# Scores of an attention stage in two 64-row halves, with the turned mask applied by a GpSimd select on the exponentials

### What is the reference?

```python
h = _layernorm(x, ln_w, ln_b)
...
qkv = h @ attn_w
q, k, v = jnp.split(qkv, 3, axis=-1)
...
scores = jnp.einsum('bqhd,bkhd->bhqk', q, k) / jnp.sqrt(jnp.float32(D))
causal = jnp.tril(jnp.ones((T, T), dtype=bool))
scores = jnp.where(causal, scores, jnp.float32(-1e+30))
p = jax.nn.softmax(scores, axis=-1)
y = jnp.einsum('bhqk,bkhd->bqhd', p, v).reshape(B, T, C)
return y @ proj_w
```

### What does the change do?

The heads are split into two halves. Heads 0 to 7 lie in rows 0 to 49 of the stacks and heads 8 to 15 in rows 64 to 113 (48 rows of parts and two for the maximum), so a lane holds half as many columns, and each part is loaded by two DMAs of half the size; the maximum rows are four DMAs instead of two. A score matmul works on 48 or 50 rows of one half, and in program order a score of one half alternates with a turned score of the other. The mask matmuls of the turned scores go; instead GpSimd sets the exponentials above the diagonal to zero with an affine select. The exponentials get four buffers (two before), and the product with the values runs two groups behind the scores, not one. The constant rows in the key stack are set with the fill of the whole stack, and `W_down` gets memory of its own.

```diff
-MAX_ROW = 96
+HALF = P // 2
+SROWS = 6 * D
+TROWS = SROWS + 2
+HP = H // 2
...
-GROUPS = ((0, 0, 4), (0, 4, 4), (1, 0, 8), (0, 8, 4), (0, 12, 4), (1, 8, 8))
+GROUPS = ((0, (0, 2), 2), (0, (2, 0), 2), (1, (0, 0), 4), (0, (4, 6), 2), (0, (6, 4), 2), (1, (4, 4), 4))
+ONES_TWICE = 1.0 + 16256 / 2 ** 23
 NG = len(GROUPS)
+PTS = 4
...
-                        sp.dma_start(
-                            dst[D * k:D * (k + 1), u, :, :],
-                            qk_dram[n, part, :, ds(b * T, T)].rearrange("(h d) t -> d h t", d=D),
-                        ).then_inc(s_ldst.sems[u], 16)
+                        for r in range(2):
+                            sp.dma_start(
+                                dst[HALF * r + D * k:HALF * r + D * (k + 1), u, :, :],
+                                qk_dram[n, part, HALF * r:HALF * (r + 1), ds(b * T, T)]
+                                .rearrange("(h d) t -> d h t", d=D),
+                            ).then_inc(s_ldst.sems[u], 16)
...
-                    sp.dma_start(QS[MAX_ROW + r:MAX_ROW + r + 1, u, :, :], mp[:, u, r, :])\
-                      .then_inc(s_mrow.sems[u], 16)
+                    for k in range(2):
+                        row_ = HALF * r + SROWS + k
+                        sp.dma_start(QS[row_:row_ + 1, u, :, :], mp[HP * r:HP * (r + 1), u, k, :])\
+                          .then_inc(s_mrow.sems[u], 16)
...
+            def cut_future(b, u, g):
+
+                kb, _, nh = GROUPS[g]
+                pool.wait_ge(s_exp.sem, s_exp.done(b, g + 1))
+                part = Pt[:, (NG * u + g) % PTS, :].rearrange("p (h t) -> p h t", h=2 * nh)[:, :, 0:P]
+                pool.affine_select(part, part, pattern=[[0, 2 * nh], [1, P]], compare_op=ALU.is_ge, fill=zero,
+                                   base=0, channel_multiplier=-1).then_inc(s_cut.sem, 1)
+
+            zero = pool.to_reg(0.0)
+
+            def attend(s, at, live):
+                for g in range(NG):
+                    if live(2):
+                        cut_future(at(2)[0], at(2)[1], g)
+                    if g == 2 and live(1):
+                        spread_values(*at(1))
+
+            run_steps(pool, B, attend, 2, loop=False)
...
+            def take_outputs(b, half):
+
+                act.wait_ge(s_pv.sem, s_pv.done(b, 3 * half + 3))
+                act.wait_ge(s_yT.sem, s_yT.done(b, half - 1))
+                nc.scalar.copy(yr[:, half, :], ps[:, 6, :]).then_inc(s_yr.sem, 1)
+
             def attend(s, at, live):
                 if not live(2):
                     return
                 b, u, turn = at(2)
                 for g in range(NG):
                     act.wait_ge(s_ST.sem, s_ST.done(b, g + 1))
-                    act.wait_ge(s_pv.sem, s_pv.done(b, g - 1))
-                    nc.scalar.activation(Pt[:, g % 2, :].rearrange("p (k n) -> p k n", k=2),
+                    act.wait_ge(s_pv.sem, s_pv.done(b, g + 1 - PTS))
+                    nc.scalar.activation(Pt[:, (NG * u + g) % PTS, :].rearrange("p (k n) -> p k n", k=2),
                                          ps[:, 2 + 2 * (g % 2):4 + 2 * (g % 2), :], ACT.Exp,
                                          scale=SCALE).then_inc(s_exp.sem, 1)
-                    if g in (3, 5):
-
-                        half = 0 if g == 3 else 1
-                        act.wait_ge(s_pv.sem, s_pv.done(b, 3 * half + 3))
-                        act.wait_ge(s_yT.sem, s_yT.done(b, half - 1))
-                        nc.scalar.copy(yr[:, half, :], ps[:, 6, :]).then_inc(s_yr.sem, 1)
-
-            run_steps(act, B, attend, 2)
+                    if g == 1 and not (isinstance(b, int) and b == 0):
+                        take_outputs(b - 1, 1)
+                    if g == 4:
+                        take_outputs(b, 0)
+                if isinstance(b, int) and b == B - 1:
+                    take_outputs(b, 1)
+
+            run_steps(act, B, attend, 2, peel=2)
...
-                    if n == 5 and live(3):
+                    if n == 7 and live(3):
                         normalise(at(3)[0], 1)
-                    if n == 9 and live(2):
-                        normalise(at(2)[0], 0)
+                    if n == 0 and live(3):
+                        normalise(at(3)[0], 0)
...
-            def scores(b, lane, n):
-
-                pe.wait_ge(s_max.sem, s_max.done(b, n - 1))
+            def score(lane, n, k):
+
+                r, bank = n % 2, ps[:, n % 2, :]
+                rows = slice(HALF * r, HALF * r + SROWS)
+                if n < 4:
+                    pair, w, q = 4 * (n // 2) + k, P, slice(0, P)
+                else:
+                    pair, w, q = 2 * (n // 2 - 2) + k, T, slice(P, T)
+                return pe.matmul(bank[:, k * w:(k + 1) * w], QS[rows, lane, pair, q], KS[rows, lane, pair, 0:w],
+                                 start=False, stop=True, skip_group_check=True)
+
+            def turned_score(lane, g, r, k):
+
+                kb, first, _ = GROUPS[g]
+                w = T - kb * P
+                rows = slice(HALF * r, HALF * r + TROWS)
+                return pe.matmul(ps[:, 2 + 2 * (g % 2) + r, k * w:(k + 1) * w],
+                                 KS[rows, lane, first[r] + k, kb * P:(kb + 1) * P],
+                                 QS[rows, lane, first[r] + k, kb * P:T], start=(k == 0), stop=True,
+                                 skip_group_check=True)
+
+            def score_mask(n):
+
                 bank = ps[:, n % 2, :]
                 if n < 4:
-                    pe.matmul(bank, ident_b[:], masks_b[:, 0].rearrange("p k c -> p (k c)"), start=True, stop=False,
+                    pe.matmul(bank, ident_b[:], masks_b[:].rearrange("p k c -> p (k c)"), start=True, stop=False,
                               skip_group_check=True)
-                    for k in range(4):
-                        ins = pe.matmul(bank[:, k * P:(k + 1) * P], QS[0:MAX_ROW, lane, 4 * n + k, 0:P],
-                                        KS[0:MAX_ROW, lane, 4 * n + k, 0:P], start=False, stop=True,
-                                        skip_group_check=True)
                 else:
-                    h = 2 * (n - 4)
                     pe.matmul(bank.rearrange("p (h k c) -> p h k c", h=2, k=2)[:, :, 1, :], ident_b[:],
-                              masks_b[:, 0, 0:2, :], start=True, stop=False, skip_group_check=True)
-                    for k in range(2):
-                        ins = pe.matmul(bank[:, k * T:(k + 1) * T], QS[0:MAX_ROW, lane, h + k, P:T],
-                                        KS[0:MAX_ROW, lane, h + k, :], start=False, stop=True,
-                                        skip_group_check=True)
-                ins.then_inc(s_S.sem, 1)
-
-            def turned_scores(b, lane, g):
-
-                kb, h0, nh = GROUPS[g]
-                pe.wait_ge(s_exp.sem, s_exp.done(b, g - 1))
-                for half in range(2):
-                    bank = ps[:, 2 + 2 * (g % 2) + half, :]
-                    if kb == 0:
-                        pe.matmul(bank.rearrange("p (h k c) -> p h k c", h=2, k=2)[:, :, 0, :], ident_b[:],
-                                  masks_b[:, 1, 0:2, :], start=True, stop=False, skip_group_check=True)
-                    else:
-                        pe.matmul(bank, ident_b[:], masks_b[:, 1].rearrange("p k c -> p (k c)"), start=True,
-                                  stop=False, skip_group_check=True)
-                    w = T - kb * P
-                    for k in range(nh // 2):
-                        h = h0 + half * nh // 2 + k
-                        ins = pe.matmul(bank[:, k * w:(k + 1) * w], KS[:, lane, h, kb * P:(kb + 1) * P],
-                                        QS[:, lane, h, kb * P:T], start=False, stop=True, skip_group_check=True)
-                ins.then_inc(s_ST.sem, 1)
+                              masks_b[:, 0:2, :], start=True, stop=False, skip_group_check=True)
+
+            def both_scores(one, two, n):
+
+                g, r = n // 2, 1 - n % 2
+                if one:
+                    pe.wait_ge(s_max.sem, s_max.done(one[0], n - 1))
+                    score_mask(n)
+                if two and n % 2 == 0:
+                    pe.wait_ge(s_exp.sem, s_exp.done(two[0], g - 1))
+                for k in range(4):
+                    if one and k < (4 if n < 4 else 2):
+                        sc = score(one[1], n, k)
+                    if two and k < GROUPS[g][2]:
+                        st = turned_score(two[1], g, r, k)
+                if one:
+                    sc.then_inc(s_S.sem, 1)
+                if two and n % 2:
+                    st.then_inc(s_ST.sem, 1)
 
             def weigh(b, u, g):
 
-                kb, h0, nh = GROUPS[g]
-                pe.wait_ge(s_exp.sem, s_exp.done(b, g + 1))
+                kb, first, nh = GROUPS[g]
+                pe.wait_ge(s_cut.sem, s_cut.done(b, g + 1))
                 if g in (0, 3):
                     pe.wait_ge(s_yr.sem, s_yr.done(b, g // 3))
                 w = T - kb * P
```

(80 more changed lines are left out.)

### What does the profiler show before the change?

One profiled execution on the slowest core, in us unless ns is written; L12 is line 12 of the kernel. 1 busy time (PEld: TensorE's weight loads), 2 busy tenths in 40 slices (PEclk: granted clock), 3 DMA queues, 4 the chain that ended last, 5 costly groups with the idle time before them and its releaser, 6 DMA issues.

```text
span 769.9 us, 12947 instructions
## 1 busy us (share of the span) xinstructions
PE 561.3 (73%) x3944; PEld 362.7 (47%) x3979; DVE 445.5 (58%) x1149; ACT 311.8 (40%) x495; POOL 254.5 (33%) x257
## 2 busy tenths in 40 slices
PE   0766125576567557999999999997746499969993
PEld 0433124243333223666666666664635256636562
DVE  5676888899687558667667667641854112212221
ACT  1655002643335431455555555564212134424441
POOL 1343950463247652000000000000227767742322
PEclk9898558788978778899999999999955799979998
DMA  7000600000014651143343443203102222221110
GB/s 193 0 0 1 255 5 1 0 1 1 0 42 91 130 170 61 19 64 48 60 62 47 58 63 46 42 3 114 52 17 63 66 83 82 65 62 47 57 45 7
DMA packets 55463, 42.79 MB, mean 56 GB/s; under 512 B 6384, under 2 KB 52851, under 8 KB 54657
## 3 DMA queue, kind: packets, MB, share of 16 engines
q1 hardware_dynamic: 49568, 34.39, 20.2%
q0 software_dynamic: 3264, 6.32, 2.3%
q10 hardware_dynamic: 2592, 1.61, 0.7%
HBM read 24.44 MB, written 17.99 MB: 55 GB/s over the span
## 4 chain that ended last, share of the span: by engine, by line
PE 43%; issue 17%; DVE 14%; POOL 13%; ACT 7%; SPq 2%; DMA 2%; DVEq 1%; POOLq 0%; ACTq 0%
PE ps L1311 8%; PE ps L1215 6%; PE ps L1201 5%; PE ps L1327 4%; ACT mix L701 3%; PE ps L1181 3%; POOL XR L514 3%; POOL sorted_in L537 3%; POOL sorted_res L537 2%; PE ps L1225 2%; DVE xs L819 2%; PE ps L1107 2%; PE ps L1178 2%; POOL rv L496 2%; SPq L392 2%
## 5 line engine op out<-in xcount | busy, mean ns | idle before, releaser
L960 DVE TENSOR_REDUCE M<-ps 128x2 f32<-128x512 f32 (+1 forms) x192 | 129.4, 686 | 49.0 <-PE ps L1173 25.2
L701 ACT ACTIVATE mix<-ps 128x1024 f32<-128x1024 f32 x96 | 97.5, 1024 | 81.9 <-PE ps L1201 81.5
L1063 DVE TENSOR_TENSOR gv<-tr,ps 128x512 f32<-128x512 f32 x38 | 26.1, 687 | 115.8 <-ACT tr L737 115.8
L1311 PE MATMUL ps<-stack_q,stack_k 128*128 x152 | 80.4, 654 | 10.4 <-ACT stack_k L731 10.3
L1094 PE MATMUL ps<-ident,xs 128*128 128x128 f32 x128 | 24.6, 326 | 81.8 <-DVE xs L819 76.6
L527 POOL COPY Vx<-V 128x128 f32 (+1 forms) x32 | 8.4, 294 | 210.7 <-PE ps L1215 210.7
L1201 PE MATMUL ps<-stack_q,stack_k 128*128 128x128 bf16 (+1 forms) x512 | 70.4, 246 | 1.2 <-issue 0.3
L1215 PE MATMUL ps<-mix,Vx 128*32 128x128 f32 (+1 forms) x1024 | 61.5, 335 | 7.4 <-ACT mix L701 6.7
L1142 PE MATMUL ps<-ga,W_qk 128*128 128x512 f32 x64 | 44.4, 856 | 26.2 <-DVE mix L930 22.1
L1094 PEld LDWEIGHTS ps<-ident,xs 128*128 128x128 f32 x128 | 17.3, 167 | 91.8 <-issue 90.7
L566 POOL DMA_INDIRECT out<-stack_k x38 | 37.5, 987 | 67.0 <-DVE stack_k L1072 61.9
(11 more groups left out here) (157 smaller groups left out, 1199.4 us busy)
## 6 DMA issues: line engine op xcount, KB each, us to landing
qk_parts<-Y SPq DMA_DIRECT2D x16, 384.0 KB, 3.0
stack_q<-qk_parts SPq DMA_DIRECT2D x96, 64.0 KB
stack_k<-qk_parts SPq DMA_DIRECT2D x96, 64.0 KB
sorted_res<-stack_q SPq DMA_DIRECT2D x2, 1225.5 KB, 9.2
stack_k<-sorted_res SPq DMA_DIRECT2D x38, 64.5 KB, 1.9
sorted_in<-stack_q SPq DMA_DIRECT2D x2, 1216.0 KB, 6.8
stack_k<-sorted_in SPq DMA_DIRECT2D x38, 64.0 KB, 2.1
X<-in_x SPq DMA_DIRECT2D x8, 256.0 KB, 7.6
```

The costliest lines, as they stand in the source:

```text
L701: nc.scalar.activation(Pt[:, g % 2, :].rearrange("p (k n) -> p k n", k=2), ps[:, 2 + 2 * (g % 2):4 + 2 * (g % 2), :], ACT.Exp, scale=SCALE ...
L960: dve.tensor_reduce(to, src, AX_X, ALU.max).then_inc(s_max.sem, 1)
L1311: ins = pe.matmul(ps[:, 1 + 2 * n + u % 2, :], hT[:, u % 2, :], W_up[:, ds(e * 2 + n * FF, FF)], start=True, stop=True)
```

### How fast was the old version?

| what | before |
|---|---|
| median of three runs | 769.19 us |
| the profiled execution's span | 769.9 us |
| attention stage, from the first score matmul in the batches' loop to the last normalised output | 288.7 to 535.4 us |
| PE busy over the span | 561.3 us (73%) |
| DVE busy | 445.5 us (58%) |
| ACT busy | 311.8 us (40%) |
| POOL busy | 254.5 us (33%) |
| DVE L960, row maxima, x192 | 129.4 us, mean 686 ns; idle before 49.0 us |
| ACT L701, exponentials, x96 | 97.5 us, mean 1024 ns; idle before 81.9 us, of it 81.5 for PE L1201 |
| PE L1201, turned scores, x512 | 70.4 us busy |
| PE L1215, product with the values, x1024 | 61.5 us busy |
| POOL L514, two-scalar arithmetic on 128x128 | mean 710 ns |
| SyncE loads of `stack_q` and `stack_k`, 64 KB each | x96 and x96 |
| SyncE stores of maximum rows into `stack_q`, 8 KB each | x32, 2.3 us to landing |

### What happened to the run time?

Faster: a run takes 2.6% less time than it did.

The changed kernel took 746.9 us (median; 744.56 to 749.26) beside 771.02 us for the kernel before, a ratio of 0.974 with a 95% interval of 0.9695 to 0.9784: faster. The profiled execution spans 747.5 us, the one before 769.9 us.

What follows compares the result with a forecast made beforehand. The prediction took SyncE's load issues and their landing, 12.7 us a batch, as the attention's likeliest limit; twelve batches gaining 1.5 us and some 15 us from steps without loads took about 33 us off 769: 736 us, range 712 to 775.

Steps and rivals of the forecast that it cites:

- SyncE's issues become the limit of the attention: Attention, SyncE queue: 24 loads a batch instead of 12, four maximum rows instead of two, 11.6 us; taken as likeliest limit.
- The estimate of 12.7 us a batch: Attention loads: start about 1.2 us before a step ends, 11.6 us of issues plus 2.3 to land, due one step later.
- The gain of the attention: Attention stage, 16 batches: twelve batches gain 1.5 us each, steps without loads some 15 together, about 33 us off 769.
- The batches without loads: Attention steps in which no loads are issued: a gain of 2 to 3 us each, some 15 us together.
- TensorE's need: Attention, TensorE: masks taken away save 1.8 us a batch, halves side by side another 2.6, leaving about 9.8 of 14.2.
- GpSimd's select: Attention, GpSimd: selects over 4,096 elements a partition at the pace of its copies, 8.5 us a batch, in parallel.
- the strongest way to slower: Attention, GpSimd: select at two-scalar arithmetic's 0.71 us for 128 elements, 23 us a batch, about 900 us; slower had chance 0.14.

### Why was the prediction right on the time, and where its reasons failed?

The prediction was 736 us, within 712 to 775, 70% for faster by over 2%; the measured 746.9 us lies inside. The sum behind it does not hold, and that the gain came out above 2% was luck: with buffer fills as long as those before put into the changed kernel, it took 758.79 us, 0.984 of the kernel before (0.977 to 0.990), so without the shorter fills a gain of over 2% is not shown. The fills were in no term of the sum.

**The main cause of the gain was missed: shorter buffer fills.** The prediction counted only the attention. Of 22.4 us between the two profiled executions, 15.2 are in stage B, where GpSimd fills buffers and nothing of the scores is computed. In the kernel before, two steps of VectorE with one tensor source (the scaling of four blocks of 128x128, then one operation on 16 elements a partition) took 10.47 and 10.46 us, each to the end of a GpSimd fill; after, with the score stacks half as large and the constant rows set with the whole fill, they took 5.50 and 0.17 us. Removing only the separate fill of two constant rows from the kernel before brought it from 770.66 to 758.93 us; giving the changed kernel fills as long as the old ones brought it from 746.9 to 758.79 us. The Trainium skill, SBUF — State Buffer, section Who interferes with whom, says that VectorE and GpSimd share a pair of ports, that `tensor_scalar` can enter the mode that uses it, and that whoever comes second is blocked for the whole instruction; an operation with two SBUF inputs contends only with a GpSimd instruction that reads SBUF. The trace agrees with both: the `TENSOR_SCALAR` operations waited to the end of a fill, and three two-input operations of VectorE on 16 elements ran in 0.18 to 0.19 us in the middle of the long fill, which reads nothing. A fourth, begun 0.09 us behind the held operation, ended with it after 10.38 us; with the fill gone it took 0.17. Whether it was held itself or only stood behind is not shown. The hint was in the profile before the change: GpSimd was busy nine tenths of a slice in which TensorE was at one tenth, and the chain that ended last ran through VectorE there for 10.40 and 10.46 us.

**That SyncE's issues become the limit of the attention was right.** 24 loads at 0.40 us and four row stores at 0.67 (forecast: 0.39 and 0.57) fill 12.4 us and more of SyncE's queue per batch, and TensorE waited 14.7 us in all for the maximum rows that stand at its end. With 12 of the 24 loads left out (eight heads then reuse the queries and keys of earlier batches) the kernel took 732.2 us and a batch 12.15 us instead of 13.58. That also takes bytes away, but the DMA engines were only 24% busy from 400 to 420 us in the changed kernel and 47% in the kernel before, so the number of issues is the likelier limit. The estimate of 12.7 us a batch was for a chain of issue and landing that starts at the last turned scores; in the trace there is no such chain in most batches: behind ten of eleven batches' stores the next loads followed within 0.8 us. At its best the period was 13.05 us. Between 339 and 396 us four periods took 13.65 to 14.57 us; in the first three the 24 loads took 10.4 to 11.1 us instead of 9.8, in the last the queue rested 1.9 us before the next loads; the granted clock was 0.83 to 0.91 in three of the four windows of 20 us from 320 to 400 us. What made those issues longer was not tried.

**The gain of the attention was oversized: 12.2 us instead of 33.** Eleven periods gave 0.86 us each (9.4 us; 14.44 us on average before, 13.58 after), not twelve of 1.5 (14.2 to 12.7). The batches without loads were to give 15: the last ones gave 7.4, nearly all by the masks that went (with the masks by matmul again they took 53.2 us instead of 46.1), and the first ones lost 4.6, where the granted clock stayed at 0.50 (below). The stages behind lost another 4.6, and began at a clock of 0.52 instead of 0.99.

**TensorE's need was undersized: 12.15 us a batch instead of 9.8.** With 12 of the 24 loads left out TensorE was busy 19.32 of 20 us, and a batch still took 12.15. The halves do overlap, pairs of 256 columns follow each other at 0.12 us. But a mask of 256 columns, a matmul of full height, is followed by another mask after 0.11 us (with the masks by matmul again) and by a half-height pair only after 0.22, and a mask starts 0.20 us after a pair that another pair would follow at 0.12. About 0.1 us at each change between full and half height, twice for each of 12 blocks of scores, is an estimated 2.4 us a batch, about the gap between 9.8 and 12.15. The Trainium skill, TensorEngine Tiling (Array Packing), section Key Properties, says that a change of the tiling mode drains TensorE; the trace agrees, with those 0.1 us. SyncE hid this loss. It also hid the mask's move: with the masks by matmul again the period was 13.74 us instead of 13.58, the whole 749.97 us instead of 746.9.

**GpSimd's select was no danger.** It took 0.63 us for 512 elements a partition and 1.09 for 1,024, about 4.7 us a batch where the prediction had 8.5, and between 320 and 480 us TensorE never waited for it. The prediction had named 23 us a batch as the strongest way to slower; the slowest rate on the page (0.71 us for 128 elements of two-scalar arithmetic) did not carry over.

### What carries over to other kernels?

Cut two traces at events they share before crediting a change: here half to two thirds of the net gain (11.9 us by the whole times, 15.2 in the traces) lay some 150 us ahead of the code that the change was about, in the length of buffer fills. Count the issues of a queue, not its bytes: splitting each load in two doubled SyncE's work at equal bytes and turned a saving on TensorE into a wait. Packing matmuls of half height pays only as far as they follow one another; each full-height matmul between them takes part of it back.

### What did the runs show that was not expected?

A fill costs by elements per partition, however few partitions it covers: 2 rows of 16,384 bf16 took 13.75 us, 128 rows of 8,192 f32 took 6.95, both about 0.85 ns an element. And VectorE's `TENSOR_SCALAR` operations on SBUF stop until GpSimd's current fill ends (10.46 us for 16 elements), while its batch statistics, which also have one source, ran beside the fills at 0.3 us each. Cutting each long fill in two made each stop shorter (6.70 and 6.94 us), but there were more of them, and the stretch stayed as long.

TensorE's granted clock in the first two batches went with the layout. These batches have only the first scores. Windows of the kernel before, and of the kernel after, some 10 us behind the first score:

```profile
299.00:304.00 5.00, 3.80 (x30) 2.01 (x31) 4.87 (x9) 0.00 (x0) 0.00 (x0) 1.00 0.01 2
```

```profile
284.00:289.00 5.00, 4.99 (x21) 1.71 (x21) 3.65 (x6) 0.00 (x0) 0.00 (x0) 0.50 0.00 0
```

With score matmuls of 96 rows the clock came to 1.00 (the 2.4 GHz level) within 10 to 15 us of the first score (in the kernel before the next two windows of 5 us then showed 0.68 and 0.64); with 48 rows it stayed at 0.50 (1.2 GHz) until after the turned scores had begun, although TensorE was busy 4.6 to 5.0 of every 5 us. All four kernels with the half-height layout showed this, and needed 37.7 to 39.8 us to the loads of the fifth batch, where the kernel before needed 34.1 and the one with a single fill 32.5. Behind the attention the clock of the first 20 us varied: 0.99 before, 0.91 there without the fill of two rows, 0.52 after, 0.89 with the old fills, 0.56 with half of the loads, 1.00 with the masks by matmul; at 0.52 a chunk of the output projection took 3.6 us and at 0.99 2.3. What sets it there was not tried.
